# Expert filters summed on TensorE in fp32, with the first bank ordered by filter column and the fillers placed anew

## The diff under test

The mixed filter is no longer summed on VectorE for image 0. VectorE makes diagonals of the four expert weights and of the residual, TensorE multiplies them with the experts' taps in fp32, one bank of the accumulator for each filter column dx, and VectorE casts and splits the sums from there. Bank 0 goes through its first 8 rows column by column, with the sums of column 2 made after the products of column 0. Ahead of the sums stand 24 fillers, not 90. In the column stage of each image 28 fillers are added (6, 6 and 4 times 4). ScalarE casts block g before it normalises chunk g + 1. Image 1 keeps kernel_steps.

```diff
@@ -229,6 +229,7 @@
         O = sb("O", [H, 2, EG, W], fp32)
+        expert_diag = O[0:C].rearrange("p s c w -> p (s c w)")[:, 0:2 * C * (NEXP + 1)].rearrange("p (e r c) -> p e r c", r=2, c=C)
@@ -312,7 +313,7 @@
-        AHEAD, HI_AHEAD, WARM = 3, 6, 90
+        AHEAD, HI_AHEAD, WARM = 3, 6, 24
         POOL_AHEAD, POOL_FIRST, WEIGHT_BANKS = 5, 3, (5, 7, 9, 10, 11, 12)
@@ -589,20 +590,45 @@
-            def conv_bank(kk, slot, last_row=None, low_weights=None):
+            def expert_sums(dx):
+                n = 3 * C
+                for j, e in enumerate((NEXP - 1, *range(NEXP - 1))):
+                    if dx == 0:
+                        pe.wait_ge(S["a_chain"], A_LOGITS + 2 + j + 1)
+                    taps = cw_last[0:C, dx * n:(dx + 1) * n] if e == NEXP - 1 else cw[0:C, e * TAPS + dx * n:e * TAPS + (dx + 1) * n]
+                    i = mm(PS[:, 2 + dx, 0:n], expert_diag[:, j, :, :].rearrange("p r c -> p (r c)"), taps, start=(j == 0),
+                           stop=(j == NEXP - 1 and dx != 1), skip_group_check=True)
+                if dx == 1:
+                    pe.wait_ge(S["a_chain"], A_W16 - 1)
+                    i = mm(PS[:, 2 + dx, C:2 * C], expert_diag[:, NEXP, :, :].rearrange("p r c -> p (r c)"), k["diag"][0:C, :],
+                           start=False, stop=True, skip_group_check=True)
+                i.then_inc(S["expert_sum"], 1)
+
+
+            def conv_bank(kk, slot, last_row=None, low_weights=None, by_columns=False):
                 o = PS[:, 6 + slot, :]
...
-                for row in range(ROWS + 2):
+                def high(row, dx):
                     lo, hi = outputs(row)
+                    w0 = (dx * 3 + lo - (row - 2)) * C
+                    mm(o[:, lo * C:(hi + 1) * C], xsw[:, bass.ds((kk * ROWS + row) * WP + dx, LW)],
+                       w16[:, w0:w0 + (hi - lo + 1) * C], start=(row == 0 and dx == 0), stop=False, skip_group_check=True)
+                if by_columns:
+                    for dx in range(3):
+                        if dx:
+                            pe.wait_ge(S["w_done"], dx)
+                        for row in range(ROWS):
+                            high(row, dx)
+                        if dx == 0:
+                            expert_sums(2)
+                for row in range(ROWS if by_columns else 0, ROWS + 2):
                     if row == ROWS and last_row is not None:
...
                     for dx in range(3):
-                        w0 = (dx * 3 + lo - (row - 2)) * C
-                        mm(o[:, lo * C:(hi + 1) * C], xsw[:, bass.ds((kk * ROWS + row) * WP + dx, LW)],
-                           w16[:, w0:w0 + (hi - lo + 1) * C], start=(row == 0 and dx == 0), stop=False, skip_group_check=True)
+                        high(row, dx)
                 if low_weights is not None:
@@ -618,9 +644,10 @@
-            def keep_warm(n, bank):
+            def keep_warm(n, bank, column=0):
                 for _ in range(n):
-                    mm(PS[0:W, bank, 0:W], k["colf"][:, 0:W], k["colf"][:, 0:W], start=True, stop=True, skip_group_check=True)
+                    mm(PS[0:W, bank, column:column + W], k["colf"][:, 0:W], k["colf"][:, 0:W], start=True, stop=True,
+                       skip_group_check=True)
@@ -950,9 +977,12 @@
                 if kk == 0:
+                    pe.wait_ge(cw_in, 2 * 16)
+                    expert_sums(0)
+                    expert_sums(1)
                     pe.wait_ge(S["block_lo"], 1)
                     pe.wait_ge(S["a_chain"], A_W16)
-                conv_bank(kk, kk % 2, last_row, low_weights)
+                conv_bank(kk, kk % 2, last_row, low_weights, kk == 0)
@@ -1014,6 +1044,7 @@
                 i.then_inc(S["sums_done"], 1)
+                keep_warm(6, 5, 2 * W)
@@ -1026,8 +1057,11 @@
                     .then_inc(S["group_sums"], 1)
+                keep_warm(6, 5, 2 * W)
                 for s in range(8, NS1):
                     next_column_step(s)
+                    if s < 12:
+                        keep_warm(4, 5, 2 * W)
                 pe.wait_ge(S["t_lo"], u0 * NS1 + NS1 - DEPTH + 2)
@@ -1230,8 +1264,8 @@
             for g in range(1, HI_AHEAD):
+                block_hi(g)
                 chunk_normal(g + 1)
-                block_hi(g)
             for b in range(IMAGES):
@@ -1362,6 +1396,37 @@
                 yield
+
+
+            def first_kernel(link):
+                dve.wait_ge(S["expd"], 1)
+                link(lambda: v.reciprocal(RSUM, SUM))
+                link(lambda: v.tensor_scalar(AW, EXPD, RSUM, None, ALU.mult))
+                unit = k["diag"][0:C, :].unsqueeze(1).to_broadcast([C, 2, C])
+                for j, e in enumerate((NEXP - 1, *range(NEXP - 1))):
+                    link(lambda: v.tensor_scalar(expert_diag[:, j, :, :], unit, AW[0:C, e:e + 1], None, ALU.mult))
+                link(lambda: tt(SD, VAR, RS, ALU.mult))
+                link(lambda: v.tensor_scalar(expert_diag[:, NEXP, :, :], unit, SD[0:C, :], None, ALU.mult))
+                block_lo(0)
+                n = 3 * C
+
+                def high(dx):
+                    dve.wait_ge(S["expert_sum"], dx + 1)
+                    return v.tensor_copy(w16[:, dx * n:(dx + 1) * n], PS[:, 2 + dx, 0:n])
+
+                def low(o, part, dx):
+                    return tt(o.rearrange("p t c -> p (t c)"), PS[part, 2 + dx, 0:n], w16[part, dx * n:(dx + 1) * n], ALU.subtract)
+                link(lambda: high(0))
+                high(1).then_inc(S["w_done"], 1)
+                block_lo(1)
+                high(2).then_inc(S["w_done"], 1)
+                upper, lower = slice(0, C), slice(C, 2 * C)
+                link(lambda: low(wshift[upper], upper, 0))
+                link(lambda: low(wshift[lower], lower, 1))
+                dve.wait_ge(S["w_done"], 2)
+                link(lambda: low(wpair[upper, 0:3], upper, 2))
+                link(lambda: low(wpair[lower, 1:4], lower, 2))
+                link.last()
@@ -1586,14 +1651,7 @@
                 logits(0, link)
-                block_lo(0)
-                steps = kernel_steps(0, link)
-                for _ in range(5):
-                    next(steps)
-                block_lo(1)
-                for _ in steps:
-                    pass
-                link.last()
+                first_kernel(link)
                 block_lo(2)
```

More of the change, by code:

```diff
@@ L278, in dynconv_dtcwt_kernel @@
             t_rows s2_first z_first s1_done t_hi t_lo s2_done z_hi z_lo m1_done r_full r_hi r_blocks r_lo m2_done y_hi y_lo
-            rp_full rp_hi rp_lo block_norm block_hi block_lo i1_done i_hi i_lo f_done o_ready i1_half i_hi_half i_lo_half f_half o_half o_half_out""".split()
+            rp_full rp_hi rp_lo block_norm block_hi block_lo i1_done i_hi i_lo f_done o_ready expert_sum w_done i1_half i_hi_half i_lo_half f_half o_half o_half_out""".split()
         S = {n: ctx.enter_context(nc.semaphore(n)) for n in names}
```

## What the kernel has to compute

```python
# x: (16, 64, 112, 112) fp32; conv_w: 4 experts x 64 x 64 x 3 x 3
def layer0(x):                               # mixture of 4 convolutions, per image
    pooled = mean(x, axis=(2, 3))
    aw = softmax(relu(pooled @ att_w1.T) @ att_w2.T, axis=1)
    out = conv(x, conv_w.reshape(4 * 64, 64, 3, 3), padding=1)
    return einsum("bkohw,bk->bohw", out.reshape(B, 4, 64, H, W), aw)

def layer1(x):                               # wavelets, block-diagonal mixing, inverse wavelets
    yl, yh = dtcwt_fwd(x)                    # filters of 13 and 19 taps along W and H
    r1, i1 = relu(complex_mul(yh, w1) + b1)
    yh2 = complex_mul((r1, i1), w2) + b2
    return dtcwt_inv(yl, yh2)

x = x + layer0(groupnorm(x, 32))
x = x + layer1(groupnorm(x, 32))
```

## Where the time went without the edit

| | before |
|---|---|
| time, median of 3 | 454.44 us (454.18 to 454.52) |
| the profiled execution's own time | 456.62 us |
| span of its slowest core | 454.8 us |
| PE busy | 417.7 us (92%) |
| DVE busy | 331.8 us (73%) |
| ACT busy | 265.6 us (58%) |
| POOL busy | 182.2 us (40%) |

### One profiled run, no edit

One profiled execution on the slowest core, in us unless ns is written; L12 is line 12 of the kernel. 1 busy time (PEld: TensorE's weight loads), 2 busy tenths in 40 slices (PEclk: granted clock), 3 DMA queues, 4 the chain that ended last, 5 costly groups with the idle time before them and its releaser, 6 DMA issues.

```text
span 454.8 us, 19866 instructions; the slowest of 8 cores (447.6 to 454.8 us)
## 1 busy us (share of the span) xinstructions
PE 417.7 (92%) x8944; PEld 379.9 (84%) x8944; DVE 331.8 (73%) x569; ACT 265.6 (58%) x379; POOL 182.2 (40%) x217
## 2 busy tenths in 40 slices
PE   0297999999999998999999999999989999999996
PEld 0197899977779996888899999987879998788996
DVE  3696986998987878887674443688897667888443
ACT  1194643878865666995333333568985456897221
POOL 1016898538652434463111454305571110564000
PEclk9999999899999999999999999999999999999999
DMA  8958783100100578107477400000000111000012
GB/s 202 318 128 170 184 188 101 32 3 5 23 8 19 140 161 211 33 4 148 130 192 165 116 2 1 3 8 4 3 6 5 54 39 57 3 4 4 21 56 72
DMA packets 34234, 34.38 MB, mean 76 GB/s; under 512 B 22239, under 2 KB 29794, under 8 KB 34146
## 3 DMA queue, kind: packets, MB, share of 16 engines
q1 hardware_dynamic: 33590, 31.50, 28.4%
q10 hardware_dynamic: 560, 1.61, 1.3%
HBM read 13.07 MB, written 6.42 MB: 43 GB/s over the span
## 4 chain that ended last, share of the span: by engine, by line
PE 73%; DVE 8%; ACT 7%; issue 3%; DMA 1%; POOL 1%; SPq 1%; ACTq 0%; DVEq 0%; POOLq 0%
PE PS L604 10%; PE PS L695 9%; PE PS L789 8%; PE PS L814 6%; PE PS L720 5%; PE PS L767 4%; PE PS L674 4%; PE PS L713 4%; PE PS L611 4%; PE PS L667 3%; PE PS L783 3%; PE PS L616 2%; ACT zr L1117 1%; PE PS L623 1%; DVE T L1268 1%
## 5 line engine op out<-in xcount | busy, mean ns | idle before, releaser
L1711 POOL TENSOR_TENSOR R<-zr,R 128x448 f16<-128x448 f32 x96 | 77.8, 832 | 77.0 <-DVE R L1450 77.0
L1268 DVE TENSOR_TENSOR Y<-PS,Y 128x768 f16<-128x768 f32 x56 | 53.5, 956 | 15.5 <-ACT Y L1124 15.2
L1442 DVE SCALAR_TENSOR_TENSOR zr<-PS,scol,zr 128x336 f16<-128x336 f32 x112 | 58.0, 559 | 5.4 <-ACT zr L1102 3.8
L604 PE MATMUL PS<-w,xs 128*128 128x192 f16 (+2 forms) x840 | 60.5, 230 | 1.2 <-DVE bank_sum L1428 0.9
L1268 DVE TENSOR_TENSOR I<-PS,I 112x896 f16<-112x896 f32 (+1 forms) x33 | 35.0, 1061 | 36.2 <-ACT I L1146 35.1
L604 PEld LDWEIGHTS PS<-w,xs 128*128 128x128 f16 x840 | 58.3, 98 | 2.2 <-DVE bank_sum L1428 1.4
L695 PE MATMUL PS<-zr,m1w 64*128 64x336 f16 x672 | 57.8, 304 | 1.5 <-ACT zr L1117 1.2
L1146 ACT CAST I<-PS 112x896 f16<-112x896 f32 x31 | 28.1, 906 | 48.8 <-PE PS L789 48.8
L789 PE MATMUL PS<-k_ihh,Y 128*128 128x112 f16 x768 | 52.4, 213 | 1.2 <-issue 1.2
L1124 ACT CAST Y<-PS 128x768 f16<-128x768 f32 x56 | 44.7, 799 | 13.5 <-PE PS L720 12.1
L1117 ACT ACTIVATE zr<-PS,k_b 128x672 f32<-128x672 f32 x56 | 46.0, 822 | 10.0 <-PE PS L695 3.8
(11 more groups left out here) (161 smaller groups left out, 986.3 us busy)
## 6 DMA issues: line engine op xcount, KB each, us to landing
xc<-in_x SPq DMA_DIRECT2D x14, 448.0 KB, 5.7
out<-O SPq DMA_DIRECT2D x31, 196.0 KB, 2.6
xs<-xring SPq DMA_DIRECT2D x28, 114.0 KB, 4.3
T<-xs SPq DMA_DIRECT2D x10, 228.0 KB, 4.1
zr<-in_cw SPq DMA_DIRECT2D x2, 864.0 KB, 9.3
xp<-xring SPq DMA_DIRECT2D x28, 57.0 KB, 2.7
Y<-in_x ACTq DMA_DIRECT2D x7, 224.0 KB, 8.2
Y<-in_x SPq DMA_DIRECT2D x7, 224.0 KB, 9.6
```

Of the source, the lines that this page charges most:

```text
L604: mm(o[:, lo * C:(hi + 1) * C], xsw[:, bass.ds((kk * ROWS + row) * WP + dx, LW)], w16[:, w0:w0 + (hi - lo + 1) * C], start=(row == 0 and d ...
L1268: return v.tensor_tensor(o, a, b_, op)
L1442: v.scalar_tensor_tensor(Z[:, slot, 1, j, :], PS[:, banks + j, 0:ZW], scol[:, p:p + 1], Z[:, slot, 0, j, :], ALU.mult, ALU.subtract).then_ ...
L1711: v.tensor_tensor(bands(slot, 1)[:, :, part, :], rt[:, slot, :, part, :], bands(slot, 0)[:, :, part, :], ALU.subtract).then_inc(S[done], 1)
```

## Timing with the edit

Slower: a run takes 1.3% more time than it did.

The change made the kernel slower. The changed kernel took 462.33 us (458.1 to 465.2, 4 runs) against 454.48 us; the ratio is 1.0132, 95% interval 1.0084 to 1.0181. The ratio leaves out the slow execution of 465.2 us, which the median still counts.

The account below looks back on a forecast made before the run. Image 0 up to the column stage was held in turn by the xp transfer (through ScalarE), VectorE, then TensorE; 454.4 - 0.9 - 0.3 + 0.4 = 453.6, put at 453.4 us for an undisturbed clock, range 451.6 to 455.4.

Parts of the forecast that it names:

- the size of a sum: Image 0, bank 0: 13 fp32 sums of 192 columns, 0.35 to 0.4 us each, 0.65 us for the first four.
- The opposite case: Bank 0: TensorE stays at low rate, 13 sums at 0.7 us, bank 2 2.5 us late, 457.0 us; slower had 0.20.
- the column stages: Added fillers keep the clock at 1.00 in image 0, 0.3 us gained; only cost in image 1, about 0.4 us.
- The transfer: Bank 2 waits 2.62 us for the transfer into xp; casting first lands it about 1.0 us earlier, near 39.9.

## Looking back

### Why the prediction was wrong

**The outcome and its main cause.** 453.4 us was forecast and 462.33 us measured, ratio 1.0132. The main cause is that TensorE now sums the experts at half its rate: after only 24 fillers a sum of 192 columns took 0.64 us, the 13 sums and the 8 products among them ran to 34 us, and bank 0 was read out 5.2 us later on core 7 (38.6 against 33.4 us). With 56 fillers ahead, all else as in the changed kernel, the sums took 0.32 us, bank 0 was read at 35.3 to 36.4 us and the ratio fell from 1.0110 (1.0059 to 1.0161) to 1.0033 (1.0013 to 1.0053) on the same chip. What was left of the delay, 2 to 3 us, is mainly the time of the 32 more fillers (24 took 2.4 us, 56 took 4.2 to 5.4 us): on the one core where the rate doubled within the first sums after 24 fillers, bank 0 was read at 33.5 us, as early as before the change. With the sums back on VectorE, 90 fillers and bank 0 row by row, but the cast first and the column fillers kept, the ratio was 1.0002 (0.9969 to 1.0035). The column fillers are a second, smaller cause: 2.6 us on a core.

**The step that failed: the size of a sum.** The prediction gave the first four sums the low rate (0.65 us) and the other nine 0.35 to 0.4 us. It took for granted that TensorE, kept busy, would reach its full rate soon after the fillers. It did with fp16 fillers: in the kernel before, their spacing went from 93 to 52 ns at 24.8 to 28.2 us, after 31 to 58 of them. In the changed kernel it issued fillers, sums and bank 0's products without a break and the spacing fell only at 35.8 to 38.7 us. The size at the low rate was right and that at the full rate nearly so (0.33); which rate would hold was wrong, and nine sums at the low one are about 2.4 us more than forecast. Bank 0's 30 high products cost more as well: 8 came 0.15 us apart and 22 took 2.7 us, 3.9 us in all against 2.0 us before.

The page "TensorE: Matmul & The Clock Gate" of the Trainium skill, section "What's actually happening", says that the slow clock is the default and that activity releases it. By that rule the sums too would have ended at the full rate, as the forecast had it; the traces agree for fp16 fillers; they do not for 24 fillers followed by fp32 sums, on 23 of the 24 core profiles that have this order. Whether it is their fp32 type or their 64 rows in place of 128 that kept the sums from raising the rate was not tried.

**The opposite case was named, and priced too low.** The prediction's strongest way to a slower kernel, with a chance of 0.20 for any slower outcome, was just this: all 13 sums at 0.7 us, bank 0 ending near 38, 457.0 us. The mechanism came true, and bank 0 was read from 38.6 us on. Its time was too low for two reasons. It took the delay's effect, 2.5 us, from the slowest core alone, where the wait for xp would have hidden part of it; cores that had not waited had no slack, and core 7 read bank 0 out 5.2 us later. And it kept the forecast of the column stages, 0.1 us lost in sum, where 2.6 us were lost. Core 7 ended 6.6 us later (454.2 against 447.6 us).

**The transfer.** Casting block g before normalising the next chunk was forecast to bring the transfer 1.0 us forward, and to be worth 0.9 us. Alone it did at least that: all cores read bank 4 at 45.6 to 46.6 us, where three had been at 47.9 to 49.5. In time it gave a ratio of 0.9976 (0.9929 to 1.0023), no resolved gain. In the changed kernel it was worth nothing: bank 2's high products ended at 44.3 us on core 3, when the transfer had long landed, as even before the change it had by 40.9 us.

**The column stages.** Forecast: 0.3 us gained in image 0, 0.4 us lost in image 1. Measured at a clock of 1.00: 1.1 us lost (10.7 against 9.6 us on core 7) and 1.5 us lost (9.9 against 8.4 us). The forecast took VectorE for the limit, and it was busy 8.73 of 9.00 us in the first of these stages; but TensorE was busy 8.57 of 9.00 there, and 28 fillers of about 0.05 us are 1.4 us. What they bought is not resolved: over all profiles (8 cores, 2 stages each) a stretch at 0.50 fell into 7 of 80 stages with fillers and 7 of 48 without. Before the change one cost 1.3 us in image 0 (10.9 against 9.6 us) and 1.7 us in image 1 (10.1 against 8.4 us); at 7 of 48 stages about 0.2 us a stage, against 1.1 and 1.5 us for the fillers. With these fillers taken out of the changed kernel the ratio was 1.0070 (1.0043 to 1.0097) in place of 1.0132 and 1.0110.

**What the sum of the parts leaves.** On core 7, 5.2, 1.1 and 1.5 us are 7.8 us, and it ended 6.6 us later; the rest was won back between the stages. The slowest core's time has a further term in the changed kernel, a wait of TensorE of 3.8 to 4.0 us for "issue" (nothing seen that would end it) and a clock of 0.50 after it. Such a wait was met in the kernel before as well (1.2 us), and in the kernel before with only the cast put first (3.4 us); whether the change made it longer stays open.

### What to carry to other kernels

Work moved to TensorE in place of fillers must be priced at the rate TensorE has at that point, and fillers can be cut only down to where the spacing of products is seen to halve: with 24 in place of 56 bank 0 came 3.5 us later here. Take the effect of a delay from the cores that have no wait behind it, not only from the slowest profiled core. Where the engine that reads and TensorE are both busy 95% of a stage, fillers in it are paid in full, so count first how often the clock falls there.

### What the runs showed of the hardware

- A stretch with a granted clock of 1.00 in the profile can still run at half rate: from 22 to 36 us every window shows 1.00, while fp32 sums took 0.64 us, fillers came 93 ns apart and bank 0's first 8 products 154 ns apart on average. With 56 fillers the sums took 0.32 us and those 8 products came 86 ns apart, and fillers later in the bank came 52 ns apart. Of the two levels, 1.2 and 2.4 GHz, the spacing shows the lower: 112 columns of a filler in 93 ns are 1.2 columns per ns, and a record of a sum takes 0.32 us against 0.16 us.
- 24 fillers and 8.6 us of fp32 sums did not bring TensorE from the low rate to the high on 23 of 24 core profiles, but once it was high it stayed so through 4.5 us of them (on all 16 cores after 56 and 90 fillers).
- A wait of TensorE of 4.0 us for "issue" at 184 us was followed by a granted clock of 0.50 for 6.8 us on one core, and of 3.4 us on another after 3.8 us; these two cores ended at 463.1 and 460.5 us, the others at 454.2 to 456.5 and 451.3 to 457.0. After the 12 such waits of 1.6 to 2.2 us the clock fell to 0.50 for 3.4 us on three cores and stayed at 1.00 on nine.
- Such waits came at fixed positions of TensorE's stream, whatever the instruction there. Counting its weight loads and products in the order of their starts, every wait for "issue" of over 0.5 us later than 50 us, on all cores of all eight profiles, stands within two of record 5738, 5991, 6244 or 8014: 253, 253 and 7 times 253 apart. The first three places were passed at 175 to 189 us and the last at 210 to 221 us, mostly while transfers filled the DMA engines (share 0.79 on core 6 from 184 to 188 us). With 90 fillers ahead of the sums the wait at record 8014 was 1.7 to 2.0 us on all eight cores, in the kernel before at most 1.3 us. The Trainium skill, page "Runtime: NRT & Kernel Launch", section "Instruction fetch mechanics", says that an engine's instructions are fetched by DMA in blocks of 256; the spacing agrees, as some instructions leave no record. That the transfers delay that fetch is argued here and was not tried.
- Where VectorE must wait for a store to land before it writes the same buffer again, a late store can hold TensorE: with 90 fillers, VectorE's wait for the store of O was 2.5 to 2.6 us on three cores and 4.2 to 4.7 us on five, and on those five TensorE then waited 1.9 to 2.4 us for a bank to be read.
